# Residual biases as products of their rows, the last MLP block in halves, a third-order root step

**Profile.** One profiled execution on the slowest core, in us unless ns is written; L12 is line 12 of the kernel. 1 busy time (PEld: TensorE's weight loads), 2 busy tenths in 40 slices (PEclk: granted clock), 3 DMA queues, 4 the chain that ended last, 5 costly groups with the idle time before them and its releaser, 6 DMA issues.

```text
span 254.9 us, 5691 instructions; the slowest of 8 cores (253.0 to 254.9 us)
## 1 busy us (share of the span) xinstructions
PE 242.9 (95%) x2316; PEld 216.3 (85%) x2316; DVE 155.1 (61%) x413; ACT 93.3 (37%) x180; POOL 54.5 (21%) x48
## 2 busy tenths in 40 slices
...
GB/s 163 310 329 337 312 31 3 3 0 1 4 3 0 3 3 0 3 0 4 165 0 3 0 0 3 4 3 0 0 3 5 0 3 0 3 0 0 0 85 82
DMA packets 3564, 11.87 MB, mean 47 GB/s; under 512 B 337, under 2 KB 1745, under 8 KB 2898
## 3 DMA queue, kind: packets, MB, share of 16 engines
...
## 4 chain that ended last, share of the span: by engine, by line
PE 84%; DVE 9%; issue 2%; POOL 2%; POOLq 1%; ACT 0%; DVEq 0%; ACTq 0%
PE ps L1601 8%; PE ps L1657 8%; PE ps L1495 8%; PE ps L1497 7%; PE ps L1496 7%; PE ps L1616 4%; PE ps L1027 4%; PE ps L1106 3%; PE ps L1546 3%; PE ps L1562 3%; PE ps L861 3%; PE ps L972 3%; PE ps L863 2%; PE ps L862 2%; PE ps L1044 2%
## 5 line engine op out<-in xcount | busy, mean ns | idle before, releaser
L1657 PE MATMUL ps<-zeros 128*128 128x128 f32 x212 | 30.7, 295 | 1.3 <-DVE ones L547 1.3
L1657 PEld LDWEIGHTS ps<-zeros 128*128 128x128 f32 x212 | 28.3, 207 | 2.7 <-DVE ones L547 1.2
L533 POOL TENSOR_TENSOR rstd<-var,minus_half 128x4 f32<-128x4 f32 x10 | 10.3, 1033 | 78.7 <-DVE var L628 78.7
L1318 POOL TENSOR_TENSOR hids_low<-hid,hids_high 128x512 fp32r<-128x512 f32 x12 | 16.2, 1350 | 32.3 <-ACT hids_high L1484 32.3
L709 DVE TENSOR_TENSOR att<-ps,masks 128x512 f32<-128x512 f32 x32 | 19.7, 683 | 1.2 <-PE ps L1027 1.1
L798 ACT ACTIVATE xn<-x,shift,rstd 128x128 f32<-128x128 f32 x20 | 8.8, 488 | 29.0 <-DVE shift L634 28.9
L1106 PE MATMUL ps<-w_f,wide 128*128 128x128 f32 x128 | 15.9, 276 | 0.1
L1399 DVE TENSOR_TENSOR hid<-silu,ps 128x512 f32<-128x512 f32 x12 | 8.2, 686 | 12.6 <-ACT silu L1477 8.1
L1106 PEld LDWEIGHTS ps<-w_f,wide 128*128 128x128 f32 x128 | 15.1, 192 | 0.9 <-ACT wide L856 0.5
L1299 POOL TENSOR_TENSOR brstd<-bvar,minus_half 128x4 f32<-128x4 f32 x4 | 4.0, 1012 | 48.4 <-DVE bvar L1337 48.4
L856 ACT ACTIVATE wide<-ps,columns 128x512 f32<-128x512 f32 x16 | 10.8, 687 | 7.4 <-PE ps L863 7.3
...
## 6 DMA issues: line engine op xcount, KB each, us to landing
...
```

Source lines behind the costliest of these rows:

```text
L533: pool.tensor_tensor(rstd[s][:], var[s][:], minus_half[:], ALU.pow)\
L1318: pool.tensor_tensor(hids[1][:, halves, :], hid[:, half, :], hids[0][:, halves, :].bitcast(F32), ALU.subtract).then_inc(hid_low[s], 1)
L1657: pe.matmul(bank(*name)[:, 0:P], zeros[:], zeros[:], start=True, stop=True)
```

**Starting point.**

| | before |
|---|---|
| time, median of 3 runs | 257.74 us (257.66 to 257.84) |
| the profiled execution's time | 256.67 us |
| its span on the slowest core | 254.9 us |
| TensorE busy | 242.9 us (95%) |
| VectorE busy | 155.1 us (61%) |
| ScalarE busy | 93.3 us (37%) |
| GpSimd busy | 54.5 us (21%) |

**Reference program.**

```python
def _scan_attn(x, ...):                       # per head of 16, H = 8
    ...                                       # q, k, v; k and v convolved along the sequence
    gates = (jax.nn.relu(gl) ** 2 + EPS)[..., None]
    attn = jnp.cumsum(gates * Z, axis=2) / (jnp.cumsum(gates, axis=2) + EPS)
    o = jnp.einsum('bhsd,bhsde->bhse', q, attn)
    nrm = jnp.linalg.norm(o, axis=3, keepdims=True)
    o = o / jnp.maximum(nrm, EPS)
    ...
    return o @ ok + ob

for i in range(L):                            # L = 2, D = 128
    x = x + _scan_attn(_ln(x, ...), ...)
    x = x + (jax.nn.gelu(_ln(x, ...) @ ff1_k[i] + ff1_b[i]) @ ff2_k[i] + ff2_b[i])
x = _ln(x, lnf_s, lnf_b) @ out_k + out_b
...
h = h + attention(_layernorm(h))              # 16 heads of 64, no softmax
h = h + (silu(n @ wg) * (n @ wu)) @ wd        # n = _layernorm(h), 768 hidden channels
```

**Modification.** The biases are no longer added by GpSimd. Their rows are split into two halves that lie in two rows of an operand, and one product of 128 columns of signs with it starts the sum of each `wo` and each `f2` in PSUM. The first of three Newton steps and the second become one third-order step. The last block of the last stream (`hid`, `hid_high`, `hid_low`, `down`) goes in halves of 256 tokens; the low half of the last two blocks is made by VectorE, and the final sum of the first half waits for the first half of `down` only. ORDER, the PSUM banks and KEEP_BUSY (106 multiplications before, 99 after) are changed throughout; all masks stand on VectorE before and after.

```diff
-KEEP_BUSY = {("spread", 0, 0, 0): 6, ("look", 0, 0, 0): 1, ("turn", 0, 0, 0): 10, ("q_bias", 0, 0, 0): 2,
-             ("kv", 0, 0, 0): 4, ("sum", 0, 0, 0): 3, ("state", 1, 0, 0): 4, ("sum", 1, 0, 0): 7,
-             ("unit", 1, 0, 0): 16, ("wo", 1, 0, 0): 1, ("f1", 0, 0, 0): 1, ("f1", 0, 0, 3): 1, ("conv", 0, 1, 0): 6,
-             ("sum", 0, 1, 0): 4, ("unit", 0, 1, 0): 9, ("wo", 0, 1, 0): 3, ("turn", 0, 3, 0): 6, ("f1", 0, 1, 0): 4,
-             ("f1", 1, 1, 0): 5, ("head", 0, 0, 0): 4, ("f2", 1, 1, 0): 3, ("b_turn", 0, 0, 0): 5,
-             ("gram", 0, 1, 0): 1}
+KEEP_BUSY = {("spread", 0, 0, 0): 6, ("look", 0, 0, 0): 1, ("q_bias", 0, 0, 0): 6, ("turn", 0, 0, 0): 2,
+             ("gate", 0, 0, 0): 1, ("sum", 0, 0, 0): 4, ("unit", 0, 0, 0): 2, ("state", 1, 0, 0): 5,
+             ("sum", 1, 0, 0): 4, ("head_bias", 0, 0, 0): 3, ("unit", 1, 0, 0): 9, ("f1", 0, 0, 0): 1,
+             ("conv", 0, 1, 0): 8, ("qk", 1, 1, 1): 6, ("unit", 0, 1, 0): 2, ("wo", 0, 1, 0): 5, ("av", 1, 1, 0): 1,
+             ("turn", 0, 3, 0): 7, ("f1", 0, 1, 0): 5, ("f1", 0, 1, 1): 1, ("turn", 0, 4, 0): 12,
+             ("head", 0, 0, 0): 1, ("f2", 1, 1, 0): 7}
...
-        elif step == "bias":
-
-            if l == 0:
-                pool.wait_ge(rows_in, 32)
-            pool.wait_ge(xn_made[s], 2 * l + 2)
-            pool.wait_ge(ln_act[s], 2 * l + 1)
-            bias = (b_f2 if l % 2 else b_o)[:, l // 2, :]
-            pool.tensor_tensor(x[s][:], x[s][:], bias.unsqueeze(1).to_broadcast([P, J, D]),
-                               ALU.add).then_inc(x_step[s], 1)
...
+        elif step == "biases_low":
+
+            dve.wait_ge(w_high, high_at["biases_high", 0])
+            dve.tensor_copy(signs[:], col["signs"])
+            dve.scalar_tensor_tensor(out=biases[:], in0=bias_rows[:], scalar=col["second"], in1=bias_high[:].bitcast(F32),
+                                     op0=ALU.mult, op1=ALU.subtract).then_inc(prep, 1)
...
-            for n in range(3):
-                dve.wait_ge(g, k + 3 + 3 * n)
-                dve.tensor_tensor(yy[s][:], y[s][:], y[s][:], ALU.mult).then_inc(g, 1)
-                dve.wait_ge(g, k + 4 + 3 * n)
-                dve.tensor_tensor(yy[s][:], yy[s][:], mh[s][:], ALU.mult).then_inc(g, 1)
-                dve.wait_ge(g, k + 5 + 3 * n)
-                if n < 2:
-                    dve.scalar_tensor_tensor(out=y[s][:], in0=yy[s][:], scalar=1.5, in1=y[s][:],
-                                             op0=ALU.add, op1=ALU.mult).then_inc(g, 1)
-                else:
-                    spread = [P, J * HEADS, HD]
-                    dve.scalar_tensor_tensor(out=sq[s][:], in0=yy[s][:].unsqueeze(2).to_broadcast(spread),
-                                             scalar=1.5, in1=y[s][:].unsqueeze(2).to_broadcast(spread),
-                                             op0=ALU.add, op1=ALU.mult).then_inc(g, 1)
+            dve.wait_ge(g, k + 3)
+            dve.tensor_tensor(yy[s][:], y[s][:], y[s][:], ALU.mult).then_inc(g, 1)
+            dve.wait_ge(g, k + 4)
+            dve.tensor_tensor(yy[s][:], yy[s][:], m2[s][:], ALU.mult).then_inc(g, 1)
+            dve.wait_ge(g, k + 5)
+            dve.tensor_scalar(m2[s][:], yy[s][:], 0.375, -1.25, ALU.mult, ALU.add).then_inc(g, 1)
+            dve.wait_ge(g, k + 6)
+            dve.tensor_tensor(yy[s][:], yy[s][:], m2[s][:], ALU.mult).then_inc(g, 1)
+            dve.wait_ge(g, k + 7)
+            dve.scalar_tensor_tensor(out=y[s][:], in0=yy[s][:], scalar=1.875, in1=y[s][:],
+                                     op0=ALU.add, op1=ALU.mult).then_inc(g, 1)
+
+            dve.wait_ge(g, k + 8)
+            dve.tensor_tensor(yy[s][:], y[s][:], y[s][:], ALU.mult).then_inc(g, 1)
+            dve.wait_ge(g, k + 9)
+            dve.tensor_tensor(yy[s][:], yy[s][:], mh[s][:], ALU.mult).then_inc(g, 1)
+            dve.wait_ge(g, k + 10)
+            spread = [P, J * HEADS, HD]
+            dve.scalar_tensor_tensor(out=sq[s][:], in0=yy[s][:].unsqueeze(2).to_broadcast(spread),
+                                     scalar=1.5, in1=y[s][:].unsqueeze(2).to_broadcast(spread),
+                                     op0=ALU.add, op1=ALU.mult).then_inc(g, 1)
...
+        elif step == "biases_high":
+
+            act.wait_ge(rows_in, 48)
+            act.activation(bias_high[:], bias_rows[:], ACT.Copy).then_inc(w_high, 1)
...
+    def add_biases(pe, out, n):
+
+        pe.wait_ge(prep, prep_at["biases_low", 0])
+        pe.matmul(out[:].rearrange("p (j d) -> p j d", j=J), signs[:].to_broadcast([P, P]),
+                  biases[:, n, :].unsqueeze(1).to_broadcast([P, J, D]), start=True, stop=False,
+                  skip_group_check=True)
...
-            out = claim(pe, "wo", s, l, inputs=[(oTn_made, l + 1)])
+                pe.wait_ge(rows_in, 48)
+            out = claim(pe, "wo", s, l)
+            add_biases(pe, out, l)
+            pe.wait_ge(oTn_made[s], l + 1)
             for j in range(J):
                 ins = pe.matmul(out[:, D * j:D * j + D], oTn[s][:, P * j:P * j + P], w_o[l],
-                                start=True, stop=True)
+                                start=False, stop=True, skip_group_check=True)
             ins.then_inc(p_out[s], 1)
 
         elif step == "f1":
@@ -1098,13 +1122,13 @@
             if l == 0:
                 pe.wait_ge(f2_in, 16 * L)
             f = j
-            inputs = [(gl_made, FC * l + f + 1)]
-            out = claim(pe, "f2", s, l, inputs=inputs) if f == 0 else bank("f2", s, l)
-            if f > 0:
-                pe.wait_ge(gl_made[s], FC * l + f + 1)
+            out = claim(pe, "f2", s, l) if f == 0 else bank("f2", s, l)
+            if f == 0:
+                add_biases(pe, out, LAYERS + l)
+            pe.wait_ge(gl_made[s], FC * l + f + 1)
             for j in range(J):
                 ins = pe.matmul(out[:, D * j:D * j + D], gl[s][:, f, P * j:P * j + P],
-                                w_f2[l][:, f, :], start=(f == 0 and j == 0), stop=(f == FC - 1),
+                                w_f2[l][:, f, :], start=False, stop=(f == FC - 1),
...
+    def tokens(s, b, n):
+
+        return slice(TOK // 2 * n, TOK // 2 * n + TOK // 2) if (s, b) == LAST else slice(0, TOK)
+
+    def low_on_vector(s, b):
+
+        return s == LAST[0] and b >= LAST[1] - 1
...
-            uses.wait_free(dve, ("hid", s, b))
-            dve.tensor_tensor(hid[:, uses.place["hid", s, b], :], silu[:, uses.place["silu", s, b], :],
-                              bank("b_up", s, b)[:], ALU.mult).then_inc(hid_made[s], 1)
+            if n == 0:
+                uses.wait_free(dve, ("hid", s, b))
+            t = tokens(s, b, n)
+            dve.tensor_tensor(hid[:, uses.place["hid", s, b], t], silu[:, uses.place["silu", s, b], t],
+                              bank("b_up", s, b)[:, t], ALU.mult).then_inc(hid_made[s], 1)
+
+        elif step == "hid_low" and low_on_vector(s, b):
+
+            dve.wait_ge(hid_high[s], b + n + 1)
+            if n == 0:
+                dve.wait_ge(hid_low[s], b)
+            half, halves, t = uses.place["hid", s, b], uses.place["hids", s, b], tokens(s, b, n)
+            dve.tensor_tensor(hids[1][:, halves, t], hid[:, half, t], hids[0][:, halves, t].bitcast(F32),
+                              ALU.subtract).then_inc(hid_low[s], 1)
 
         elif step == "add":
 
 
-            dve.wait_ge(p_down[s], HC)
+            dve.wait_ge(p_down[s], HC + (b if s == LAST[0] else 0))
...
-            act.wait_ge(hid_made[s], b + 1)
-            uses.wait_free(act, ("hids", s, b))
-            act.activation(hids[0][:, uses.place["hids", s, b], :], hid[:, uses.place["hid", s, b], :],
+            act.wait_ge(hid_made[s], b + n + 1)
+            if n == 0:
+                uses.wait_free(act, ("hids", s, b))
+            t = tokens(s, b, n)
+            act.activation(hids[0][:, uses.place["hids", s, b], t], hid[:, uses.place["hid", s, b], t],
...
-            pe.wait_ge(hid_low[s], b + 1)
+            pe.wait_ge(hid_low[s], b + n + 1)
             halves = uses.place["hids", s, b]
-            for j in range(J):
+            for j in (range(NB * n, NB * n + NB) if (s, b) == LAST else range(J)):
...
+        "second": (r == P // 4)[:, None],
+        "signs": ((r == P // 4) * 1 - (r == 0))[:, None],
...
```

More of the change, by code:

```diff
@@ L53 @@
 START_UP = ("ids", "spread", "hot", "look", "kv_high", "kv_low", "kv_bias", "kv_add", "q_high", "q_low", "q_bias", "q_add", "q_parts",
-            "gate_spread", "f1_high", "f1_low", "f1_bias", "f1_add", "head_high", "head_low", "head_bias", "head_add")
-TOWER = ("embed", "stats", "pow", "xn", "turn", "high", "low", "bias", "q", "q_out", "kv", "kv_out", "conv",
+            "gate_spread", "biases_high", "biases_low",
+            "f1_high", "f1_low", "f1_bias", "f1_add", "head_high", "head_low", "head_bias", "head_add")
+TOWER = ("embed", "stats", "pow", "xn", "turn", "high", "low", "q", "q_out", "kv", "kv_out", "conv",
```

(63 more changed lines are left out.)

148 lines of the change are left out of this document (71 added, 77 removed).

**After the run.** The kernel now needs 1.3% less time.

| | before | after |
|---|---|---|
| time, median | 257.70 us (257.09 to 257.84, 4 runs) | 254.37 us (253.56 to 254.46, 4 runs) |
| the profiled execution's time | 256.67 us | 254.46 us |
| its span on the slowest core | 254.9 us | 252.7 us |

The ratio is 0.9868, 95% interval 0.9843 to 0.9894: 3.4 us faster. The two traces differ by 2.2 us only, because the profiled execution of before was a quick one. In later runs the kernel before took near 256.8 or near 257.7 us, in two groups. Executions of 270 us and more, in which TensorE had less clock on one die, are left out of the ratios.

What follows compares the result with a forecast made beforehand. TensorE was taken to bound the kernel, busy 242.9 of 254.9 us. From 257.7 us, 1.9 us for the tail and 0.1 us for the rest were subtracted, giving 255.7 us, range 253.7 to 258.2.

Steps and rivals of the forecast that it cites:

- all the rest together at 0.1 us: Tower, outside the tail: fillers, bias products, GpSimd adds and root together near zero, between 1 us less and 1.5 us more; 0.1 us subtracted.
- The tail saves 1.9 us: Last block: halves overlap across VectorE, ScalarE and TensorE, hid to last product near 2.8 us, first final sum 0.6 us earlier.
- The GpSimd adds ran beside other work: Tower: removing eight GpSimd adds of 1.27 us each counts nothing, since no engine is recorded as waiting for them.
- Eight products of 0.25 to 0.4 us: Tower, TensorE: eight new bias products of 128x512 add 2.0 to 3.2 us in all.
- 2.0 us of fillers: Tower, TensorE: products of zeros issued during waits fall from 106 to 99, 0.29 us each, saving 2.0 us.
- The root saves 0.8 us over four uses: Root chain: one small VectorE operation less per use, 0.19 us and its handshake, if the new order lets it count.
- The order can't be priced: Whole kernel: the changed order of work got no size and widened the range to 253.7 to 258.2 us.
- The way to slower that I had named: Tower: VectorE late with products' inputs, eight products paid in full, 3 us added, tail under 2; near 259.0 us; slower 0.17.

**Why the prediction came out on the right side, and where a step of it was wrong.**

Forecast was 255.7 us, 2.0 us faster; measured were 254.37 us, 3.4 us faster (ratio 0.9868). The main cause of the gain is the new tail (last block in halves, low parts on VectorE), which alone makes the kernel before 1.5 us faster (ratio 0.9943) and whose removal from the changed kernel costs 1.7 us by the medians and 2.2 us by the ratios. Next come the shorter root (1.06 us slower without it by the medians, 1.0 us in the trace) and the GpSimd adds taken out of VectorE's way at the start (0.85 us for one add moved in the kernel before). The prediction had the tail right and put all the rest together at 0.1 us; that rest gave 1.6 us of the 3.2 us that the traces show between cores whose output went out at its usual pace.

1. *The tail saves 1.9 us: 4.3 us from hid to last product become 2.8, and the first final sum starts earlier.* Right. The trace has 2.7 us from hid (245.23) to the end of the last product (247.97), and the final sums start 2.3 us after hid where they started 4.3 us after. From the last up product to the end of the kernel it is 7.3 us instead of 8.9, 1.6 us less, and the times with the tail alone and without it give 1.5 to 2.2 us.
2. *The GpSimd adds ran beside other work and no engine is recorded as waiting for them; I count nothing.* This step failed. The first add held a VectorE operation for 1.1 us, and the second stream's first product in the tower waits for what comes out of it (its normalized x, to be transposed). With that one add moved later in the kernel before, the operation went from 1.25 back to 0.16 us and the kernel was 0.85 us faster. I had looked for waits. An operation that is held shows as a long operation: its group of ten has a mean of 0.27 us, which hides one of 1.25.
3. *Eight products of 0.25 to 0.4 us come on TensorE's path, 2.0 to 3.2 us, against 2.0 us of fillers.* Wrong in size, and that the two errors nearly cancelled was luck. With the adds back on GpSimd in place of the products, it is 188.1 to 188.2 us from the end of the first stream's first attention to the last up product, and 188.4 us with the products: 0.1 to 0.3 us for the seven of them that lie there. One of them takes 0.40 to 0.48 us of TensorE, a little over my estimate, but they are issued ahead of the wait for the product's own input, which I take for the reason why they cost so little. The fillers fell by 2.5 us of busy time (30.7 to 28.2), but fillers stand in for waits, so their number need save nothing by itself. The sum also counted the root's gain beside the fewer fillers, though a shorter wait is what makes fillers fewer.
4. *The root saves 0.8 us over four uses, if the order lets it count.* Right in mechanism: 1.0 us in the trace, 1.06 us by the medians. The chain is shorter by 0.24 us; four times that is 1.0 us, where I had put 0.8. The chain of small dependent operations was on the path although fillers ran beside it.
5. *The order can't be priced.* With the new order alone (adds behind the second root on GpSimd, three Newton steps, whole last block) the kernel was 0.6 us slower than before (ratio 1.0024). It removed the half clock that six of eight cores had for 3.4 us after TensorE idled near 120 us. That was worth 0.6 us a core, by the trace of the kernel before with eight fillers put into the idle stretch. The order lost about twice that elsewhere: with the longer root and the held operation in both, the start is 0.5 us longer (43.3 against 42.8) and the stretch behind it 0.8 us (189.1 against 188.3 in the cores without the half clock). So the order gains nothing without the new parts; what it gives together with them was not measured. The clock was in the page before the prediction (one slice at 0.7) and I passed over it.

The way to slower that I had named, products paid in full and VectorE late in the tower, near 259.0 us and so outside my own range of 253.7 to 258.2, did not come: the products are nearly hidden, and with the adds gone VectorE is early at the start, where it counts.

Of the rule for the held operation: the Trainium skill, "SBUF — State Buffer", section "Who interferes with whom", says that a VectorE instruction with two inputs in SBUF contends with a GpSimd instruction that reads SBUF, and that whichever comes first keeps the shared ports for its whole length. The trace agrees: `shift` on VectorE has the two inputs `mv` and `rstd`, the add on GpSimd reads `x` and the bias rows; GpSimd's began 0.06 us earlier, and VectorE's ended with it, at 1.25 us in place of 0.16.

What stays open: the output's transfers. From the end of the last product to the end it takes 3.7 to 3.9 us in six cores of the changed kernel, but 4.5 and 4.7 us in two, and these two set the time. Cores with about 1 us more there, behind the final sums, are found in six of the eight traces of the experiments, with the old tail and with the new one, two of them of the kernel before with a small alteration. So it does not take the change to bring them about; why they come is not shown. The two groups of times of the kernel before are 0.9 us apart, which would fit the same thing, but no trace of the slower group was kept. About 1.0 us of the measured 3.4 is the difference between the profiled execution of the kernel before (256.67 us) and its median (257.70). Nor was the tail taken apart: how much of it the halves give, how much VectorE in GpSimd's place, and how much the earlier first sum, is not shown.
